# Two PSUM banks for each group of four tiles, and the first ternary weight made on GpSimd and turned by DMA

### What does this kernel compute?

```python
def bitlinear158(x, w, b):                   # w1: 1024 x 256, w2: 256 x 1024
    xq = act_quant(rms_norm(x))              # per row: round(x * 127 / max|x|) * max|x| / 127
    wq = weight_quant(w)                     # ternary: clip(round(w / mean|w|), -1, 1) * mean|w|
    return jnp.einsum('bsd,od->bso', xq, wq) + b

def ffn(x):
    h = gelu(silu(bitlinear158(x, w1, b1)), approximate=False)
    return bitlinear158(layer_norm(h, ln_g, ln_b), w2, b2)

x = x + tanh(g_xattn[0]) * attention(_layernorm(x), ctx, mask)   # keys and values are both ctx
x = x + tanh(g_ffn[0]) * ffn(_layernorm(x))
```

### Which lines change?

Each group gets a pair of banks: groups 0 and 3 share one pair, and groups 1 and 2 have pairs of their own (group 2's is the second half of `ps_z`). `x_c`, `qT`, `r_part` and `rT` get a slot for each of the 16 tiles, and `q2` and `q2T` lie in the memory of `xcT`. The first four tiles of the first matmul use one `ps_z` buffer in turn. GpSimd rounds, clips and converts w1 in three passes, and two DMA transposes turn it. The order of the loads and the lists of all engines change. The sums of the second matmul's first four tiles go to four banks in place of two halves of one. The diff, cut:

```diff
+        w1T = sb("w1T", [P, FC * DC, P], BF16)
+        w1_cols = w1T[:, :, :].rearrange("p (k c) o -> p c k o", c=DC)
...
+        x_c = sb("x_c", [P, B, D])
...
+        qT = sb("qT", [P, B, DC, P], BF16)
+        r_part = sb("r_part", [P, B, KB], BF16)
+        rT = sb("rT", [KB, B, P], BF16)
...
+        q2 = xcT[:, 0:RING // 2, :, :].rearrange("p a b c -> p (a b c)").bitcast(F16).rearrange("p (q f) -> p q f", q=QR)
+        q2T = xcT[:, RING // 2:RING, :, :].rearrange("p a b c -> p (a b c)").bitcast(F16)\
+            .rearrange("p (q k s) -> p q k s", q=QR, k=FC)
...
-        ps_w = ps_z[:, 0:2, :].rearrange("p b f -> p (b f)").bitcast(BF16)
-
-        def front_bank(n, i):
-
-            if n == 1:
-                return (ps_z[:, 2, :], ps_z[:, 3, :], ps_o[:, :])[i]
-            return ps_f[:, i, :]
+        pairs = ((ps_f[:, 0, :], ps_f[:, 1, :]), (ps_f[:, 2, :], ps_o[:, :]), (ps_z[:, 2, :], ps_z[:, 3, :]),
+                 (ps_f[:, 0, :], ps_f[:, 1, :]))
+        ps_sums = ps_z[:, 3, 0:2]
+
+        def turn_bank(t):
+
+            if t < 2 * GT and t % 2:
+                return ps_z[:, t // GT, :]
+            return pairs[t // GT][0]
 
...
         def z_buffer(t):
-
-            return 0 if t < 3 else t % 2
+            return 0 if t < ZB else (t - ZB + 1) % 2
...
         def ps_result(t):
-
-            if t < GT:
-                return ps_o[:, t % 2 * D:(t % 2 + 1) * D]
             return (ps_o[:, 0:D], ps_f[:, 0, 0:D], ps_f[:, 1, 0:D], ps_f[:, 2, 0:D])[t % GT]
...
+            def turn_w1(h):
+                sp.wait_ge(s_wq[0], h + 1)
+                sp.dma_start_transpose(w1T[:, h * FC:(h + 1) * FC, :],
+                                       w1_q[:, h * GT:(h + 1) * GT, :].rearrange("p a b -> p (a b)")).then_inc(s_wT[0], 16)
+
+            def turn_w2(c):
+                sp.wait_ge(s_wq[1], c + 1)
+                sp.dma_start_transpose(w2T[:, :, c * P:(c + 1) * P], w2_q[:, c, :]).then_inc(s_wT[1], 16)
...
             load_w1()
             load_x(0)
-            load_w2()
+            load_gates()
             load_ctx(0)
             load_x(1)
+            load_x(2)
+            load_w2()
+            load_ctx(1)
+            load_x(3)
+            load_ctx(2)
+            load_ctx(3)
             load_b2()
-            load_x(2)
-            load_x(3)
-            load_ctx(1)
-            load_gates()
+            bias_rows()
             load_ln()
-            load_ctx(2)
-            bias_rows()
-            turn_w2()
-            load_ctx(3)
-            for t in range(0, 5):
+            turn_w1(0)
+            turn_w1(1)
+            turn_w2(0)
+            turn_w2(1)
+            for t in range(0, 12):
                 turn_q2(t)
             store(0, 2)
...
+            def w_half(i, h):
+                if i == 0:
+                    return w1_in[:, h * GT:(h + 1) * GT, :].rearrange("p a b -> p (a b)")
+                return w2_in[:, h, :]
+
+            def round_w(i, h):
+                pool.wait_ge(s_wunit, i + 1)
+                pool.tensor_scalar(w_half(i, h), w_half(i, h), winv[:, i:i + 1], ROUND32, ALU.mult, ALU.add)\
+                    .then_inc(s_wround[i], 1)
+
+            def clip_w(i, h):
+                pool.wait_ge(s_wround[i], h + 1)
+                pool.tensor_scalar(w_half(i, h), w_half(i, h), ROUND32 + 1.0, ROUND32 - 1.0, ALU.min, ALU.max)\
+                    .then_inc(s_wclip[i], 1)
+
+            def ternary(i, h):
+                pool.wait_ge(s_wclip[i], h + 1)
+                to = w1_q[:, h * GT:(h + 1) * GT, :].rearrange("p a b -> p (a b)") if i == 0 else w2_q[:, h, :]
+                pool.tensor_scalar(to, w_half(i, h), -ROUND32, 1.0, ALU.add, ALU.mult).then_inc(s_wq[i], 1)
...
             centre_x(0)
+            round_w(0, 0)
+            round_w(0, 1)
             power_x(0)
             centre_x(1)
+            centre_x(2)
             power_x(1)
             power_x(2)
-            ternary_w2()
+            round_w(1, 0)
+            round_w(1, 1)
+            clip_w(0, 0)
+            clip_w(0, 1)
+            ternary(0, 0)
             power_x1(0)
+            ternary(0, 1)
+            gated_b2()
             inverse_parts(0)
-            centre_x(2)
+            centre_x(3)
+            clip_w(1, 0)
+            clip_w(1, 1)
+            ternary(1, 0)
+            power_x(3)
+            ternary(1, 1)
+            residual(0)
             power_x1(1)
-            power_x(3)
-            gated_b2()
-            inverse_parts(1)
-            residual(0)
-            centre_x(3)
             centre_x1(2)
             power_x1(2)
+            inverse_parts(1)
             inverse_parts(2)
             residual(1)
             power_h(0)
+            power_x1(3)
             centre_x1(3)
             residual(2)
-            power_x1(3)
-            residual(3)
+            quantise2(0)
+            inverse_parts(3)
             power_h(1)
-            inverse_parts(3)
-            for t in range(0, 4):
+            power_h(2)
+            for t in range(1, 8):
                 quantise2(t)
-            power_h(2)
             power_y(0)
-            for t in range(4, 9):
-                quantise2(t)
             power_h(3)
             power_h(4)
             power_y(1)
+            for t in range(8, 12):
+                quantise2(t)
             power_y(2)
-            for t in range(9, 16):
+            power_y(3)
+            for t in range(12, 16):
                 quantise2(t)
-            power_y(3)
             power_y(4)
+            residual(3)
...
-            def round_w1():
...
             abs_weights(0)
+            tanh_gates()
+            for t in range(0, 4):
+                copy_xc(t)
             abs_weights(1)
             for t in range(0, 4):
+                softmax(t)
+            copy_probs(0)
+            for t in range(4, 11):
                 copy_xc(t)
-            round_w1()
-            for t in range(0, 4):
-                softmax(t)
-            tanh_gates()
-            copy_probs(0)
-            for t in range(4, 8):
-                copy_xc(t)
-            for t in range(4, 8):
+            softmax(4)
+            softmax(5)
+            copy_xc(11)
+            for t in range(6, 11):
                 softmax(t)
             copy_probs(1)
-            for t in range(8, 12):
-                copy_xc(t)
+            softmax(11)
             silu(0)
-            for t in range(8, 12):
-                softmax(t)
+            copy_xc(12)
             copy_probs(2)
-            for t in range(1, 6):
-                silu(t)
+            silu(1)
+            copy_xc(13)
+            silu(2)
+            copy_xc(14)
+            silu(3)
+            copy_xc(15)
             for t in range(0, 4):
                 gelu(t)
-            copy_xc(12)
-            copy_xc(13)
-            variance(0)
-            variance(1)
-            copy_xc(14)
-            copy_xc(15)
-            variance(2)
-            variance(3)
             for t in range(12, 16):
                 softmax(t)
+            for t in range(0, 4):
+                variance(t)
             copy_probs(3)
-            for t in range(6, 12):
+            for t in range(4, 12):
                 silu(t)
-            for t in range(4, 8):
+            for t in range(4, 9):
                 gelu(t)
             for t in range(4, 8):
                 variance(t)
+            for t in range(9, 12):
+                gelu(t)
             square(0)
-            for t in range(8, 12):
-                gelu(t)
-            for t in range(1, 4):
-                square(t)
             for t in range(8, 12):
                 variance(t)
             silu(12)
-            square(4)
-            square(5)
             silu(13)
-            square(6)
+            for t in range(1, 5):
+                square(t)
             silu(14)
             silu(15)
+            gelu(12)
+            gelu(13)
+            square(5)
+            gelu(14)
+            gelu(15)
+            variance(12)
+            square(6)
             square(7)
-            for t in range(12, 16):
-                gelu(t)
-            for t in range(12, 16):
+            for t in range(13, 16):
...
-            def turn_w1():
...
                 if t == 0:
                     pe.wait_ge(ld_rows, 16 * PARTS * PARTS)
-                    pe.wait_ge(s_w1T, 1)
+                    pe.wait_ge(s_wT[0], 16 * 2)
+                    pe.wait_ge(s_xcT, 2 * GT)
                 if t % GT == 0:
                     pe.wait_ge(s_qT[n], 1)
                     pe.wait_ge(s_rT, n + 1)
-                if t == 3:
-                    pe.wait_ge(s_qT[1], 1)
-                    pe.wait_ge(s_rT, 2)
+                if t == ZB:
...
             weight_sums(0)
-            for t in range(0, 4):
+            for t in range(0, 3):
                 turn(t)
-            for t in range(0, 4):
+            scores(0)
+            turn(3)
+            for t in range(1, 4):
                 scores(t)
```

(212 more changed lines are left out.)

135 lines of the change are left out of this document (39 added, 96 removed).

### What did one profiled run look like?

How to read it: one execution, slowest core, us unless ns; L and a number is a source line. 1 busy time by engine, 2 the same in 40 slices (tenths; PEclk the granted TensorE clock), 3 DMA queues, 4 the chain that set the end, 5 groups by cost and what they waited for, 6 DMA issues and landing times.

```text
span 153.5 us, 1963 instructions
## 1 busy us (share of the span) xinstructions
PE 95.3 (62%) x536; PEld 60.6 (39%) x540; DVE 125.8 (82%) x287; ACT 107.7 (70%) x185; POOL 82.0 (53%) x122
## 2 busy tenths in 40 slices
PE   0029978739898897499787011006757056896991
PEld 0028757617673533385432010002224022554690
DVE  6055587998967948194999999799999999999993
ACT  3447754241588689999888989999999969990000
POOL 7443816935265975402006950899640945688550
PEclk9999999955999999559999655555699655569999
DMA  4999960056000000000000000003900335236943
GB/s 121 386 392 291 392 232 3 4 104 169 0 2 2 0 4 0 0 0 0 0 2 4 0 0 0 0 0 79 196 0 0 68 96 122 55 68 155 250 148 137
DMA packets 23388, 13.38 MB, mean 87 GB/s; under 512 B 15561, under 2 KB 22865, under 8 KB 23378
## 3 DMA queue, kind: packets, MB, share of 16 engines
q1 hardware_dynamic: 23360, 13.26, 30.1%
q10 hardware_dynamic: 18, 0.01, 0.0%
HBM read 7.48 MB, written 2.10 MB: 62 GB/s over the span
## 4 chain that ended last, share of the span: by engine, by line
DVE 29%; issue 12%; POOL 7%; ACT 1%; PE 1%; DVEq 1%; POOLq 0%
DVE amax L1007 9%; DVE hy L1002 8%; POOL x_all L447 4%; DVE hy L990 3%; DVE x_all L1044 3%; POOL rstd_h L452 1%; POOL x_c L425 1%; DVE x_all L910 1%; DVE a L1031 1%; DVE m_st L916 1%; ACT probs L550 1%; DVE cl L1014 1%; PE ps_f L722 1%; POOL f L399 1%; DVE q2T L1036 1%
## 5 line engine op out<-in xcount | busy, mean ns | idle before, releaser
L753 PE MATMUL ps_z<-w1T,qT 128*128 128x512 bf16 x60 | 19.8, 409 | 5.2 <-ACT hg L567 3.8
L458 POOL TENSOR_SCALAR q<-hy,c 128x1024 f16<-128x1024 f32 x16 | 18.0, 1122 | 9.1 <-DVE c L1016 8.0
L1002 DVE SCALAR_TENSOR_TENSOR hy<-hy,rstd_h,lnb 128x1024 f32<-128x1024 f32 x16 | 19.7, 1278 | 2.0 <-POOL rstd_h L452 2.0
L567 ACT ACTIVATE hg<-ps_z,a 128x1024 f32<-128x1024 f32 x16 | 17.6, 1112 | 3.9 <-PE ps_z L754 3.8
L990 DVE SCALAR_TENSOR_TENSOR hy<-hg,nmu,lng 128x1024 f32<-128x1024 f32 x16 | 19.7, 1274 | 0.1
L586 ACT ACTIVATE junk<-hg,nmu 128x1024 bf16<-128x1024 f32 x16 | 18.2, 1137 | 2.0 <-DVE nmu L979 2.0
L1007 DVE TENSOR_REDUCE amax<-hy 128x1 f32<-128x1024 f32 x16 | 18.6, 1207 | 0.0
L452 POOL TENSOR_TENSOR rstd_h<-ve_h,power_g 128x4 f32<-128x4 f32 (+1 forms) x5 | 7.3, 1467 | 20.2 <-DVE ve_h L997 20.2
L572 ACT ACTIVATE hg<-hg 128x1024 f32<-128x1024 f32 x16 | 16.7, 1044 | 0.0
L592 ACT ACTIVATE junk<-hy 128x1024 bf16<-128x1024 f32 x16 | 16.7, 1042 | 0.0
L783 PE MATMUL ps_o<-w2T,q2T 128*128 128x256 bf16 x56 | 9.8, 333 | 10.0 <-DVE x_all L1044 8.1
(11 more groups left out here) (150 smaller groups left out, 258.6 us busy)
## 6 DMA issues: line engine op xcount, KB each, us to landing
hy<-in_L_ffn_w_dram SPq DMA_DIRECT2D x2, 1024.0 KB, 6.9
x_all<-in_x_dram SPq DMA_DIRECT2D x4, 512.0 KB, 10.1
ctx_all<-in_ctx_dram SPq DMA_DIRECT2D x4, 512.0 KB, 8.6
out_dram<-x_all SPq DMA_DIRECT2D x8, 256.0 KB, 2.2
lng<-in_L_ffn_ln_g_dram SPq DMA_DIRECT2D x1, 512.0 KB, 6.6
lnb<-in_L_ffn_ln_b_dram SPq DMA_DIRECT2D x1, 512.0 KB, 8.1
q2T<-q SPq DMA_TRANSPOSE x12, 2.8
b_rows<-b_part SPq DMA_DIRECT2D x9, 2.0 KB
```

Source lines behind the costliest of these rows:

```text
L458: pool.tensor_scalar(q2[:, t % QR, :], hy[:, t % RING, :], c2[:, t:t + 1], MAGIC, ALU.mult, ALU.add)\
L567: act.activation(hg[:, t % RING, :], ps_z[:, 2 * zb:2 * zb + 2, :].rearrange("p b f -> p (b f)"), ACT.Silu, scale=a1[:, t:t + 1]).then_inc ...
L753: pe.matmul(z, qT[:, t % RING, c, :], w1T[:, c, h * HALF:(h + 1) * HALF], start=(c == 0), stop=False)
L1002: dve.scalar_tensor_tensor(out=hy[:, t % RING, :], in0=hy[:, t % RING, :], scalar=rstd_h[:, t:t + 1], in1=lnb[:, :], op0=ALU.mult, op1=ALU ...
```

### How long did it take before?

| | us |
|---|---|
| median of 3 runs | 156.78 (155.94 to 156.99) |
| profiled execution, its own time | 155.36 |
| span in its profile | 153.5 |
| VectorE busy | 125.8 (82%) |
| ScalarE busy | 107.7 (70%) |
| TensorE busy | 95.3 (62%) |
| GpSimd busy | 82.0 (53%) |

### What was predicted before the run?

The prediction took VectorE to bound the second half, with ScalarE setting its start. A start 2 to 3 us earlier and 2 us for the residual, less up to 0.5, gave 156.78 less 4.5: 152.2 us, between 147.0 and 158.5.

### Did it help?

Run time went down by 4.1%.

| | before | changed |
|---|---|---|
| median, us | 156.88 (155.94 to 157.21, 4 runs) | 150.52 (149.18 to 151.15, 4 runs) |
| ratio | 1 | 0.9592 [0.9516, 0.9669] |
| profiled execution, its own time | 155.36 | 151.15 |
| span in its profile | 153.5 | 149.4 |
| VectorE busy | 125.8 | 125.6 |

The change makes the kernel about 4% faster. The two profiled executions lie 4.1 us apart in their spans, the medians 6.4 us.

A forecast was written before the change was run, and what follows sets the result against it.

The forecast's parts named there:

- The layer norm starts 2 to 3 us earlier: Start of the wide part, at 64.74 us before the change: claimed to come 2 to 3 us earlier.
- VectorE bounds the second half: From the first layer norm on: VectorE works nearly without a pause, 15.92 us of the 17 from 82 us.
- The clip and the copy of w1 matter little by themselves: Before VectorE's 3.39 us wait: taking w1's clip (1.29 us) and copy off VectorE was claimed to matter little.
- Part of the wait for x goes: x loads ahead of the large w2 load: claimed to remove part of the 3.29 us wait for x.
- Moving the last residual takes away a collision worth 2 us; at the end it may cost 0.5 us: Last residual moved to the end: VectorE's 2.42 us pass becomes about 0.15, saving 2 us; cost up to 0.5 us.
- the sum of 4.5 us: Whole kernel: wide part 2 to 3 us earlier, plus 2 us for the residual, less up to 0.5 us.
- The feared ways to the slow side: w1's GpSimd passes and DMA transposes end after group 2's scores, or single buffer holds SiLUs: about 160 us; slower: 0.15.

### Why was the prediction right, and where its reasons were not?

The prediction was 152.2 us, faster, within 147.0 to 158.5; the kernel took 150.52 us in place of 156.88.

**The main cause.** The change fills the idle time that VectorE had between 44 us and the layer norm: it waited 8.0 us there before and does not wait at all now. The attention of groups 1 and 2 is finished ahead of it, and ScalarE does twelve tiles' Exps in one stretch. The price is 5.5 us more waiting before 44 us, and the net, with 1.3 us less after 65 us, is 3.8 of the 4.1 us between the profiled spans. Two parts were undone one at a time in the changed kernel, and without either nothing of the gain is left: with the Exp stretch split in two it took 158.02 us (span 156.8 in place of 149.4), and with w1 made in the old way 154.2 us, 1.0015 times the kernel before on the same chip (span 152.4). So both are needed, and their prices, 7.4 and 3.0 us of span, add up to more than twice the gain: they are what each costs when it is missing in the new lists, not what each brought. The test of the Exp stretch changes the order on ScalarE and one turn on TensorE. What the new PSUM banks are worth is not shown: they were not tried alone in the kernel before, since all engines' lists would have to change with them.

**"The layer norm starts 2 to 3 us earlier."** Right in size: its first pass starts 2.24 us earlier (62.91 in place of 65.15 us). The way was different. The prediction had ScalarE set this start. ScalarE's four GELUs now end 6.2 us earlier, and VectorE's own list is last: eight quantising passes end at 61.0 us, four of them stretched to 809 to 895 ns while GpSimd's residual passes ran from 56.9 to 59.8 us.

**"VectorE bounds the second half."** This holds for the kernel before and only in part for the changed one, where ScalarE is as tight: it was busy for 16.98 of the 17 us from 82 us, VectorE waited 1.2 us for it before 99 us, and the chain of work that ended last runs through ScalarE and TensorE from 39 to 103 us. In every variant of the changed kernel the rest from the first norm pass to the end takes 85.7 to 87.1 us, but ScalarE's list was shifted along with this pass in each, so it is not shown that VectorE's start alone sets the time. In the old arrangement it does not: with two SiLUs moved behind the GELUs the kernel before started the norm 3.4 us earlier and took 160.46 us, because the last group's attention then came 6.13 us late.

**"The clip and the copy of w1 matter little by themselves."** This step failed for the changed kernel. With w1 made in the old way there, the first SiLU started 3.7 us later and the kernel took 154.2 us, a span 3.0 us longer: ScalarE's rounding, TensorE's turn and VectorE's copy lie one behind the other on the way to the first SiLU. For the kernel before the step holds: with w1 made on GpSimd and turned by DMA alone, it took 157.83 us, ratio 1.0104 [1.0000, 1.0208]. The copy had stood in a wait there. Without the transposes TensorE's granted clock fell, and the readout took 3.44 us in place of 1.99.

**"Part of the wait for x goes."** It fell from 3.29 to 0.60 us, and gained next to nothing: VectorE's wait for the first group's scores behind it rose from 0.66 to 2.85 us. With the old order of the loads put back the kernel took 151.98 us, a span 1.2 us longer, and there it is the first ctx, landing behind w2, that holds up TensorE's first turn by 2.2 us.

**"Moving the last residual takes away a collision worth 2 us; at the end it may cost 0.5 us."** The 2 us failed. The pass of 2.42 us fell to 0.15 us, but with the residual put back in the middle the kernel took 149.9 us, no more than the changed one. About 1.5 us of collisions came back on VectorE, and its waits for ScalarE, 1.2 us, went: what is taken from VectorE there turns into waiting. The 0.5 us for the end were right, it is 0.6 us. VectorE's busy time fell by only 0.2 us in all, though 2.5 us of w1 passes left it: other passes meet GpSimd now, the eight quantising passes above all (4.14 us in place of twice 1.14, 1.9 us more). So the sum of 4.5 us came near the 4.1 us between the spans by luck: 2 us for the residual, which is worth nothing, stand in place of the 1.9 us by which the part behind the first norm pass became shorter. Of these, VectorE's shorter waits are 1.3 us; where the rest comes from is not shown.

**The feared ways to the slow side.** Neither came. GpSimd had w1's ternary form ready at 31.9 us, and the first matmul of the wide part, at 39.2 us, did not wait for it but followed VectorE's copy at 39.0 us. The single `ps_z` buffer cost ScalarE 3.5 us of waits for matmuls between 40 and 65 us, against 2.4 us before. VectorE did not wait meanwhile, but the chain of work that ended last goes through these waits, so the buffer may have a price; no run gives it.

### What carries over to other kernels?

Where one engine is bound to the end, account for a change in that engine's idle time, stretch by stretch, and not in the busy time it saves: here the busy time stayed the same and nearly the whole gain between the two traces was 4 us less waiting. Ask also what the next engine does there: about 1.5 us taken from VectorE were worth nothing where ScalarE was just as full. A part of a rescheduling can be worth 3 us in the new order and nothing in the old one, so price each part by undoing it in the changed kernel as well as by doing it alone. Before an early start is counted as a gain, look which other chain must arrive in the same list: work moved ahead in one engine's list can hold up the next group by more than it gained.

### What did the runs show of the hardware?

In the kernel before, TensorE's granted clock fell when work was taken from it. It stood at 1.00 (2.4 GHz) while it turned w1 and then read out group 0 in 1.99 us; with the sixteen transposes gone it paused 1.42 us before the next ones, the granted clock went to 0.68 on average over 3 us, a mix of the two levels 2.4 and 1.2 GHz, and the same eight matmuls took 3.44 us. The changed kernel has the same dip at the same place (0.58 from 25 to 28 us, readout 3.26 us). The Trainium skill, "TensorE: Matmul & The Clock Gate", section "What's actually happening", states that the slow level is the default and that activity releases it; these rows agree.

VectorE's quantising pass (one float32 input of 128x256 in SBUF, float16 out) takes 340 ns by itself and 809 to 895 ns beside GpSimd's residual passes of 728 to 774 ns; the two engines' passes then alternate, one of each in about 0.73 us. Reductions over 1,024 elements keep their 1.2 us beside the same residual passes (four in 4.58 us from 76.79 us on). The Trainium skill, "GPSIMD Engine Reference", section "1. Specifications", states that GpSimd shares its SBUF interfaces with VectorE, with contention for VectorE's instructions that are in a two-port mode or have two SBUF inputs. The reductions have one input and agree. The quantising pass has one input too, and the traces don't show its mode, so whether it agrees is open. The collisions are not tied to the residual passes: with these moved back, a quantising pass met GpSimd's own quantising pass, and four of them took 2.03 us in place of 1.14.
